# A Mamba block, a quantised MLP and a routed MLP on one core: two z weights loaded earlier, and e of four blocks moved from the chunk slots to the last C rows

**Trace summary.** The page is one execution under the profiler, slowest core; times in us unless marked ns, Lnnn a source line. Parts: engine busy times, 40 slices in busy tenths (PEclk is TensorE's granted clock), DMA queues, the critical chain, the costliest instruction groups (busy, mean ns, idle before and its releaser), DMA issues.

```text
span 1658.4 us, 19268 instructions
## 1 busy us (share of the span) xinstructions
PE 1415.7 (85%) x5374; PEld 811.2 (49%) x5382; DVE 1321.6 (80%) x2196; ACT 802.4 (48%) x1369; POOL 1033.5 (62%) x672
## 2 busy tenths in 40 slices
PE   7588678997799899998799899998699899646994
PEld 4333234443465565444465565444456564334783
DVE  4588999687899999696899999786899999774212
ACT  3675444247445765337444765347544654131131
POOL 0399899104899898303899898403999898422001
PEclk9799889999799999999799999999799999868997
DMA  3550000414346683504446673604445773601984
GB/s 120 223 190 25 1 0 31 141 32 183 134 153 217 211 246 111 187 26 177 161 146 223 213 238 104 206 26 156 182 147 183 219 240 103 240 25 43 351 327 136
DMA packets 94073, 252.13 MB, mean 152 GB/s; under 512 B 11024, under 2 KB 11152, under 8 KB 88848
## 3 DMA queue, kind: packets, MB, share of 16 engines
q1 hardware_dynamic: 86688, 229.93, 40.9%
q0 software_dynamic: 5120, 16.78, 3.0%
q10 hardware_dynamic: 2160, 4.19, 0.8%
HBM read 207.87 MB, written 42.99 MB: 151 GB/s over the span
## 4 chain that ended last, share of the span: by engine, by line
PE 45%; DVE 20%; issue 14%; POOL 13%; ACT 4%; DMA 3%; DVEq 0%; POOLq 0%; SPq 0%; ACTq 0%
PE bank L1991 10%; POOL work L674 6%; DVE bank L1306 5%; PE bank L1831 5%; PE bank L2117 5%; PE bank L1921 4%; PE bank L1926 4%; PE bank L2020 3%; PE bank L1915 2%; PE bank L1844 2%; PE bank L2012 2%; DVE pairs L1316 2%; PE bank L1967 2%; DVE work L1316 1%; DMA wst<-in_w_in 1%
## 5 line engine op out<-in xcount | busy, mean ns | idle before, releaser
L674 POOL TENSOR_TENSOR work<-du,BB 128x1024 f32<-128x1024 f32 x255 | 599.1, 2357 | 5.4 <-DVE work L1577 3.5
L962 ACT ACTIVATE bank<-delta,A_sb 128x512 f32<-128x512 f32 x512 | 349.2, 690 | 450.7 <-DVE pairs L1316 242.3
L1306 DVE TENSOR_TENSOR_SCAN bank<-bank,work 128x512 f32<-128x512 f32 x432 | 522.0, 1220 | 27.3 <-POOL work L674 21.1
L1991 PEld LDWEIGHTS bank<-x3T,ew_up 128*128 128x128 f32 x1488 | 217.9, 193 | 73.7 <-issue 63.7
L1991 PE MATMUL bank<-x3T,ew_up 128*128 128x128 f32 (+1 forms) x1488 | 239.7, 306 | 2.2 <-issue 2.2
L1316 DVE TENSOR_TENSOR pairs<-bank,CB 128x512 f32<-128x512 f32 x240 | 161.7, 674 | 4.7 <-PE bank L1926 2.9
L1921 PE MATMUL bank<-pairs,ident 128*128 128x512 f32 x160 | 90.4, 649 | 47.0 <-POOL pairs L727 18.4
L1316 DVE TENSOR_TENSOR work<-bank,CB 128x512 f32<-128x512 f32 x192 | 128.9, 671 | 0.0
L624 POOL TENSOR_TENSOR col<-col,halfpow 128x4 f32<-128x4 f32 (+1 forms) x8 | 7.3, 912 | 191.4 <-DVE col L1454 191.4
L1844 PE MATMUL bank<-xT,wst 128*128 128x512 f32 x256 | 120.4, 617 | 4.6 <-DMA wst<-in_w_in 4.6
L2117 PE MATMUL bank<-wst,zg 128*128 128x512 f32 x256 | 117.0, 593 | 0.8 <-DVE zg L1326 0.8
(11 more groups left out here) (263 smaller groups left out, 2364.5 us busy)
## 6 DMA issues: line engine op xcount, KB each, us to landing
ew_up<-in_exp_w SPq DMA_DIRECT2D x93, 512.0 KB, 3.8
ew_dn<-in_exp_w SPq DMA_DIRECT2D x93, 256.0 KB, 4.3
hm<-xs_dram SPq DMA_DIRECT2D x69, 256.0 KB, 4.6
ys_dram<-x3T SPq DMA_DIRECT2D x69, 256.0 KB, 4.3
wst<-in_w_in SPq DMA_DIRECT2D x64, 256.0 KB, 2.7
BB<-bc_dram SPq DMA_DIRECT2D x16, 1024.0 KB, 7.3
CB<-bc_dram SPq DMA_DIRECT2D x16, 1024.0 KB, 9.8
wst<-in_out_w SPq DMA_DIRECT2D x32, 256.0 KB, 3.0
```

Of the source, the lines that this page charges most:

```text
L674: nc.gpsimd.tensor_tensor(dBu[:, k % CHUNK_SLOTS, :, :], du[:, j % 2:j % 2 + 1, :].broadcast_to([P, 2, T]), BB[:, n0:n0 + 2, :], ALU.mult) ...
L962: nc.scalar.activation(R[q % RING][:, :], delta[:, j, :], ACT.Exp, scale=A_sb[:, j, n:n + 1]).then_inc(S["da_ready"], 1)
L1306: V.tensor_tensor_scan(prod[c % (2 * PAIR_SLOTS)] if on_pool(q) else R[q % RING][:, :], R[q % RING][:, :], dBu[:, c // 2 % CHUNK_SLOTS, c ...
L1991: ins = mm(gu_bank(v)[:, part * n:(part + 1) * n], w[:, part * D + k * P:part * D + (k + 1) * P], rhs, start=(k == 0), stop=(k == KD - 1))
```

**Timings so far.**

- median of 3 runs: 1658.12 us (1655.14 to 1658.79)
- profiled execution: 1660.13 us, span 1658.4 us
- TensorE matmul busy: 1415.7 us, 85%
- VectorE busy: 1321.6 us, 80%
- GpSimd busy: 1033.5 us, 62%
- ScalarE busy: 802.4 us, 48%
- GpSimd, chunks (L674): 255 x 2357 ns
- VectorE, scans into PSUM (L1306): 432, idle before them 27.3 us, of it 21.1 us for GpSimd's chunks
- broadcasts of B and C: 16 each of 1024 KB, median 7.3 and 9.8 us from issue to landing

**Task.**

```python
# layer 1: selective scan (inner width 1024 = 8 blocks of 128 channels, 16 states)
xz = in_proj(norm(x)); xi, z = split(xz)          # "xi" and "z" of 8 blocks each
u = silu(causal_conv4(xi))
dt, Bc, Cc = split(x_proj(u))                     # B and C: 16 rows of 512
delta = softplus(dt_proj(dt) + bias)
h[t] = h[t-1] * exp(delta[t] * A) + delta[t] * u[t] * B[t]    # for each channel and state
y = (sum over states of h * C + u * D) * silu(z)
x = x + out_proj(y)
# layer 2: two int8-quantised linears with smoothing and a silu gate
x = x + smooth_quant_mlp(norm(x))
# layer 3: 16 experts, top 2, and one shared MLP
x = x + moe(norm(x)) + sigmoid(gate) * shared(norm(x))
```

**Change tried.** The weights of z blocks 4 and 5 are loaded before the B and C rows go to DRAM (batches 1 to 3). e of blocks 4 to 7 moves to CB rows 13, 15, 12 and 14; the broadcast of C rows 12 to 15 gets a semaphore of its own and waits until all of delta is ready, behind the first expert loads. ScalarE waits for the last readers of those CB rows in the quantised layer. On GpSimd chunk 2 now stands before the softplus sums of blocks 4 to 7, chunk 3 before the four subtractions, and neither waits for delta.

```diff
-            return pairs[:, m, :] if m < 4 else work[:, 4096 + (m - 4) * T:4096 + (m - 3) * T]
+            return pairs[:, m, :] if m < 4 else CB[:, (13, 15, 12, 14)[m - 4], :]
...
+        def b_rows_in(eng, b, n):
+            eng.wait_ge(bcast[n // 4], (16 if n >= 12 else 32) * (b + 1))
+
+        def c_rows_in(eng, b, n):
+            if n >= 12:
+                eng.wait_ge(S["c_last"], 16 * (b + 1))
+            else:
+                eng.wait_ge(bcast[n // 4], 32 * (b + 1))
...
-            def broadcast(b, g):
-                for half, dst in enumerate((BB, CB)):
-                    rows = bc_dram[half * NS + 4 * g:half * NS + 4 * g + 4, :]
-                    sp.dma_start(dst[:, 4 * g:4 * g + 4, :],
-                                 rows.rearrange("n t -> (n t)").partition_broadcast(P)
-                                 .rearrange("p (n t) -> p n t", n=4)).then_inc(bcast[g], 16)
+            def broadcast(b, g, half):
+
+                dst, landed = ((BB, bcast[g]), (CB, S["c_last"] if g == 3 else bcast[g]))[half]
+                if b > 0 and g == 3 and half == 1:
+                    sp.wait_ge(S["delta_ready"], NBLK * (b + 1))
+                rows = bc_dram[half * NS + 4 * g:half * NS + 4 * g + 4, :]
+                sp.dma_start(dst[:, 4 * g:4 * g + 4, :],
+                             rows.rearrange("n t -> (n t)").partition_broadcast(P)
+                             .rearrange("p (n t) -> p n t", n=4)).then_inc(landed, 16)
+
+            def broadcasts(b, g):
+                for half in range(2):
+                    broadcast(b, g, half)
...
                 weights("z", b, 0, 4)
+                if b > 0:
+                    weights("z", b, 4, 6)
                 bc_rows(b)
 
                 if b > 0:
                     wait(sp, "q_ready", 4 * TT * (b - 1) + 2 * TT)
-                    broadcast(b, 0)
-                    weights("z", b, 4, NBLK)
+                    broadcasts(b, 0)
+                    weights("z", b, 6, NBLK)
                     wait(sp, "lin_ps", 2 * TT * b)
-                    broadcast(b, 1)
+                    broadcasts(b, 1)
                     weights("o", b, 0, 4)
                     wait(sp, "linkO", 3 * TT * b)
-                    broadcast(b, 2)
-                    broadcast(b, 3)
+                    broadcasts(b, 2)
+                    broadcast(b, 3, 0)
                     load_first_experts(b - 1)
+                    broadcast(b, 3, 1)
                     load_experts(b - 1)
...
                 pool.wait_ge(S["du_ready"], NBLK * b + j + 1)
-                pool.wait_ge(bcast[n0 // 4], 32 * (b + 1))
+                b_rows_in(pool, b, n0)
                 wait(pool, "scan_done", UNITS * b + 2 * (k - CHUNK_SLOTS + 1))
-                if k in (2, 3) and b > 0:
-                    pool.wait_ge(S["delta_ready"], NBLK * b + 2 * k + 2)
...
+                        if k > (1 if b > 0 else 0):
+                            chunk(b, k)
                         if k == 2 and b > 0:
                             for i in range(4, 8):
                                 softplus_sum(b, i)
-                            for i in range(4, 6):
-                                softplus_less(b, i)
-                        if k > (1 if b > 0 else 0):
-                            chunk(b, k)
-                        if k == 2 and b > 0:
-                            for i in range(6, 8):
+                        if k == 3 and b > 0:
+                            for i in range(4, 8):
                                 softplus_less(b, i)
...
                     if a == 0 and m >= 4:
                         sc.wait_ge(S["sp_lost"], m - 3)
+                    elif m == 4:
+                        sc.wait_ge(S["sbc_ps"], 2 * (2 * a - 1) + 1)
+                    elif m == 6:
+                        sc.wait_ge(S["wsc_ps"], 2 * a)
+                    elif m == 7:
+                        sc.wait_ge(S["linkO"], 3 * TT * (a - 1) + 2 * TT)
...
-                        ve.wait_ge(bcast[c % NS // 4], 32 * (b + 1))
+                        c_rows_in(ve, b, c % NS)
...
-                    ve.wait_ge(bcast[n // 4], 32 * (b + 1))
+                    c_rows_in(ve, b, n)
```

More of the change, by code:

```diff
@@ L328, in build @@
             "xi_ps xpad_ready conv_done u_ready z_ps z_ready bc_ps tok_ps tok_ready bc_ready bc_out dt_ps dt_ready dl_ps "
-            "sp_abs sp_exp relu_ready sp_w_ready sp_ln_ready sp_lost sum_ready z_silu delta_ready "
+            "sp_abs sp_exp relu_ready sp_w_ready sp_ln_ready sp_lost sum_ready z_silu c_last delta_ready "
             "a_shift_ready "
@@ L580, in _ @@
                     for g in range(4):
-                        broadcast(b, g)
+                        broadcasts(b, g)
                     weights("z", b, 4, NBLK)
```

**Outcome.** New time over old: 0.9971, so close to no change.

| | before | after |
|---|---|---|
| median | 1659.32 us (20 runs, 1653.87 to 1666.46) | 1654.62 us (20 runs, 1650.06 to 1662.02) |
| ratio | | 0.9971, 95% interval 0.9959 to 0.9984 |
| span of the profiled execution | 1658.4 us | 1655.8 us |
| VectorE busy | 1321.6 us | 1332.4 us |
| GpSimd busy | 1033.5 us | 1036.1 us |

The kernel became 4.7 us faster, between 2.7 and 6.8 by the interval. The forecast was 10.

The account below looks back on a forecast made before the run. Bounds: the gap between scan stages (TensorE's wait for z weights) and the scan's first units (GpSimd's chunks). 3 x 2.4 + 2 x 1.5 = 10.2 us off 1658.1 gives 1648; predicted 1648.5 us, range 1643.5 to 1655.

Parts of the forecast that it names:

- Weights: Gaps where TensorE waits at z of block 4: loading weights earlier brings 1.5 us of 3.9 to the scan, in two gaps.
- Order on GpSimd: Start of the scan: chunk 2 fills GpSimd's idle 2.50 us, so chunk 4 and x3 copies come 2.4 us earlier per gap.
- The late broadcast: Last C rows, issued after the four subtractions on GpSimd, should land before unit 12 of the scan asks for them.
- The way to a slower kernel that the prediction named: Last C rows land after unit 12 wants them, holding each scan stage some 6 us: about 1666 us; slower given 0.08.

Follow-up runs that it names:

- the last two kernels: The changed kernel with chunk 2 held until VectorE's last softplus rounding, 1647.59 us; the changed kernel with ScalarE's x3 copies two units earlier, 1642.77 us.

**Why the prediction was right in direction and wrong in size.**

**The main cause.** The kernel became 4.7 us faster (1659.3 to 1654.6, ratio 0.9971), and by the medians that is the earlier z weights: with them alone it took 0.9975 of the time before (interval 0.9956 to 0.9994), 4.1 us less. The other half of the change, chunk 2 (GpSimd's third block of scan inputs) made early, with e of the softplus moved to the C rows, was worth nothing that can be measured: alone 0.9992, interval 0.9969 to 1.0015. The forecast was 10.2 us, 7.2 of them from this half.

**Weights: right, a little undersized.** The prediction held that TensorE loses a 2.15 us wait and 1.8 us of low clock at z of block 4 in two of the three gaps between scan stages, and that 1.5 us of it would reach the scan, as long as ScalarE had waited for that product. In the gap of batch 2 TensorE's granted clock was 0.68 during that product and 1.00 during the next. With the weights alone the wait was gone, the first scan came 2.2 and 2.5 us earlier in the two gaps and unit 8 of the scan (of 128, counted from 0) 2.1 and 2.9 us, and in the first gap nothing moved: some 5 us where the forecast had 3. Part of the 2.9 is not the weights' wait: in that gap the first shared expert's products took 3.72 us and not 5.41.

**Order on GpSimd: the step that failed.** The prediction said that chunk 2 fills GpSimd's 2.50 us of idle time, "so everything behind it, chunk 4 and the copies of x3 too, comes about 2.4 us earlier", 7.2 us for three gaps. Chunk 4 did: with both halves together it came 4.1 us earlier against the gap's first dt product, where 3.9 was forecast. The copies of x3 did not. Idle time of GpSimd was taken as free, but VectorE was making the softplus terms of blocks 6 and 7 just then, from SBUF to SBUF, and an instruction of these that met a GpSimd instruction stood until it was over: 0.41 us became 2.58 beside chunk 2, 0.69 became 1.64 beside the first softplus sum. With this half of the change alone the first scan came 2.9 to 3.1 us later than before. ScalarE's decay of unit 5 waits for VectorE's product of an earlier unit, and so for that scan; the x3 copies (the input of the router and the experts) stand behind that decay in ScalarE's program, and the logits, the first expert and the first sum of products on TensorE follow; VectorE's product of unit 8 waited 1.87 us for that sum. The start of the stage had been bound by GpSimd's chunks and by this chain almost alike (in the kernel before, the product of unit 8 already waited 0.39 to 0.45 us for that sum), and the prediction looked only at the chunks.

Two runs show both links. Keeping chunk 2 of the changed kernel back until VectorE had made its last rounding brought the scan 3.1 us and x3 2.6 us forward, and unit 8 by 1.3 to 1.9 us in each gap, although chunk 4 came 0.7 us later: 0.9911 of the time before. Leaving VectorE held as in the changed kernel, but moving the x3 copies from behind that decay two units up in ScalarE's program, brought x3 3.3 us and unit 8 1.9 to 2.6 us forward: 0.9891. Of these two gains, 14.8 and 18.1 us against the kernel before, the parts measured in the gaps account for about 11 and 13 us. Another 3.3 and 2.9 us lie behind the last scan, in a stretch that no run edited and in which TensorE's granted clock was higher in these two traces; why it was stays open. Nor was it tried whether moving the x3 copies would pay in the kernel before, without the change.

**The late broadcast: right.** The last C rows were issued at 806.1 us and were there at 810.8 us, before unit 8's product was begun, four units ahead of their use. The way to a slower kernel that the prediction named did not come about.

**The low clock.** The first shared expert's products, which wait on this chain, took 5.41 us before and 3.72 after in batch 2. Busy time by stretch, granted clock in the third column from the right; before:

```profile
808.80:814.00 5.20, 5.20 (x17) 4.28 (x18) 5.17 (x8) 2.23 (x5) 5.20 (x4) 0.67 0.01 3
```

after:

```profile
809.60:813.10 3.50, 3.50 (x17) 3.10 (x17) 2.70 (x4) 1.60 (x5) 3.50 (x4) 1.00 0.12 47
```

A granted share of 1.00 is 2.4 GHz and 0.67 a mix of that and 1.2 GHz. Before either, TensorE had stood for 7.0 or 9.95 us ahead of the logits and had run those below full clock. So the late x3 was partly paid back: with the early chunk 2 and the weights left where they were, x3 came 3.0 us later in the gap of batch 1, the first sum 0.2 us later. But the lateness alone does not account for the clock. These products took 3.72 us in every gap of the four kernels with the new order, also of the two in which x3 came about as early as in the kernel before, and 5.34 to 5.41 us in every gap of the kernel before and in two of three with the weights alone. What decides it stays open. The forecast had no term for it, and it is a part of what the last two kernels gain.

**What to carry to other kernels.**

Idle time on GpSimd was not free here, because VectorE was working from SBUF to SBUF meanwhile: before an instruction is moved there, look at what VectorE does in that stretch, since the cost shows as longer instructions and not as a wait. The page "SBUF — State Buffer" of the Trainium skill, in its section "Summary: rules for kernel authors", says to schedule whichever of the two is off the critical path; here that was GpSimd's chunk, and keeping it back 1.69 us brought unit 8 forward by 1.3 to 1.9 us in each gap. And when a wait is removed, follow the next chain to the same point in program order: here the x3 copies stood behind a decay that had nothing to do with them, and moving them, on top of the change, gave more than the change had (6.8 us against 6.1 at unit 8, summed over the three gaps).

**What the runs showed of the hardware that was not expected.**

How long a row of GpSimd instructions without a gap keeps a VectorE instruction out is not fixed. At the start of the scan three VectorE instructions in sequence each stood beside one GpSimd instruction (2.88, 2.58 and 1.64 us beside chunk 1, chunk 2 and the first sum), and GpSimd's four sums took 5.55 us where they had taken 4.94, so both sides waited. In the middle of the scan of batch 2 it went otherwise in two of the six traces. Timelines of VectorE and GpSimd, with the weights alone:

```profile
936.14 7.25 DVE L1254 SCALAR_TENSOR_TENSOR shift<-mv,rstd 128x4 f32<-128x4 f32 x1
```

```profile
936.28 2.34 POOL L676 TENSOR_TENSOR work<-du,BB 128x1024 f32<-128x1024 f32 x1
...
942.12 1.25 POOL L664 TENSOR_TENSOR du<-delta,u 128x512 f32<-128x512 f32 x1
944.70 2.35 POOL L676 TENSOR_TENSOR work<-du,BB 128x1024 f32<-128x1024 f32 x1 [1.33 <-DVE bank L1308]
```

This small instruction, a step of the next batch's layer norm with two SBUF inputs, took 0.15 to 0.17 us at the same place in the other four traces. Here it stood while GpSimd ran four instructions, and ended at 943.4 with the last of them, when GpSimd itself had to wait for a scan. From unit 8 to the last scan this stage took 239.6 us, and 231.2 in the kernel before. In the trace of the kernel with chunk 2 kept back the same instruction took 7.25 us too. What decides whether it is held is not shown, nor how often it happens in executions that were not traced.

Held time is counted as busy and not as a wait: VectorE's busy total rose by 10.8 us from before to after with no added instruction.
